# Skip products, third-row copies and row splits in another order at the head of two chunk loops

### What is the reference?

```python
x = x + silu(spectral0(gn(x)) + gn(x) @ W_res + b_res)          # layer 0, both signs of the row frequency
x = x + (spectral1(gn(x)) + gn(x) @ skip_kernel + skip_bias)    # layer 1, real part of a full inverse transform
```

### Which lines change?

`THIRD_BY_ACT` = 2: ScalarE now makes the third rows of g = 0 and g = 1, GpSimd only those of g = 2 and 3 (and it waits for the one before, so that `third` counts in order). `HIGH_BEFORE` = 3: the high part of g = 3 is made after the high split of product n = 1. `LOW_AT` gets another order. In layer 0 skip products 0, 1, 2 stand at t = -8, -4 and 0, number 3 follows the first sum product; before, 0 to 3 stood at t = -8, -6, -4, -2.

```diff
         QG = C // 16
-        LOW_AT = {-S_EARLY: ((0, 0), (1, 0), (0, 1), (0, 2), (1, 1)), 2 - S_EARLY: ((0, 3), (1, 2)), 4 - S_EARLY: ((1, 3),)}
+        THIRD_BY_ACT, HIGH_BEFORE = 2, 3
+        LOW_AT = {-S_EARLY: ((0, 0), (1, 0), (0, 1), (1, 1), (0, 2)), 3 - S_EARLY: ((1, 2), (0, 3)), 4 - S_EARLY: ((1, 3),)}
...
-            for g in range(QG):
+            for g in groups:
                 split(slice(0, R2), g).then_inc(high, 1)
-                if g == 0:
+                if g < THIRD_BY_ACT:
                     split(slice(2 * R2, 3 * R2), g).then_inc(third, 1)
...
-            for g in range(1, QG):
+            for g in range(THIRD_BY_ACT, QG):
                 pool.wait_ge(high, g + 1)
+                pool.wait_ge(third, g)
...
+                SKIP_AT = (-S_EARLY, 4 - S_EARLY, 0)
...
-                        if t in (-8, -6, -4, -2):
-                            skip_product(t // 2 + AHEAD)
+                        if t in SKIP_AT:
+                            skip_product(SKIP_AT.index(t))
...
-                        if AHEAD <= t + AHEAD - 1 < NCH:
+                        if AHEAD - 1 <= t + AHEAD - 1 < NCH:
                             skip_product(t + AHEAD - 1)
...
-                    rows_by_act(Qf, Q16, high, third)
+                    rows_by_act(range(HIGH_BEFORE), Qf, Q16, high, third)
...
                             s_high(s_bank(Sp, Fp, n), K3, 0, Sh, n).then_inc(sh_ready, 1)
+                            if n == 1:
+                                rows_by_act(range(HIGH_BEFORE, QG), Qf, Q16, high, third)
```

More of the change, by code:

```diff
@@ L518, in program, with rows_by_act @@
         QG = C // 16
-        LOW_AT = {-S_EARLY: ((0, 0), (1, 0), (0, 1), (0, 2), (1, 1)), 2 - S_EARLY: ((0, 3), (1, 2)), 4 - S_EARLY: ((1, 3),)}
+        THIRD_BY_ACT, HIGH_BEFORE = 2, 3
+        LOW_AT = {-S_EARLY: ((0, 0), (1, 0), (0, 1), (1, 1), (0, 2)), 3 - S_EARLY: ((1, 2), (0, 3)), 4 - S_EARLY: ((1, 3),)}
         def sixteen(rows, g):
             return rows[:, 16 * g:16 * g + 16]
-        def rows_by_act(Qf, Q16, high, third):
+        def rows_by_act(groups, Qf, Q16, high, third):
             def split(rows, g):
                 return nc.scalar.activation(sixteen(Q16[rows], g)[:, :, 0], sixteen(Qf, g), ACT.Copy, scale=tau[0:R2, 0:1])
-            for g in range(QG):
+            for g in groups:
                 split(slice(0, R2), g).then_inc(high, 1)
-                if g == 0:
+                if g < THIRD_BY_ACT:
                     split(slice(2 * R2, 3 * R2), g).then_inc(third, 1)
         def rows_by_pool(pool, Q16, high, third):
-            for g in range(1, QG):
+            for g in range(THIRD_BY_ACT, QG):
                 pool.wait_ge(high, g + 1)
+                pool.wait_ge(third, g)
                 nc.gpsimd.tensor_copy(sixteen(Q16[2 * R2:], g)[:, :, 0], sixteen(Q16[0:R2], g)[:, :, 0]).then_inc(third, 1)
```

### What did one profiled run look like?

One profiled execution on the slowest core, in us unless ns is written; L12 is line 12 of the kernel. 1 busy time (PEld: TensorE's weight loads), 2 busy tenths in 40 slices (PEclk: granted clock), 3 DMA queues, 4 the chain that ended last, 5 costly groups with the idle time before them and its releaser, 6 DMA issues. The chain is left out here.

```text
span 367.3 us, 7568 instructions; the slowest of 8 cores (356.5 to 367.3 us)
## 1 busy us (share of the span) xinstructions
PE 279.9 (76%) x2932; PEld 176.0 (48%) x2932; DVE 240.0 (65%) x790; ACT 178.1 (49%) x313; POOL 91.7 (25%) x94
## 2 busy tenths in 40 slices
PE   0568866847676689998989999965856788769993
PEld 0112411533232588986767877533425444444441
DVE  0088679937211770466887699887549685987992
ACT  1012511451212844786855655643556366885553
POOL 0000000004000206866869788910102000000000
PEclk9998988996898656999999999989885787998998
DMA  7997999999999941597885884480700069354777
GB/s 198 314 326 260 302 333 334 343 337 326 331 319 343 354 151 62 171 270 246 249 285 177 280 284 161 148 316 3 240 2 0 2 201 368 122 230 202 327 318 304
DMA packets 14232, 87.56 MB, mean 238 GB/s; under 512 B 1812, under 2 KB 2420, under 8 KB 6772
## 3 DMA queue, kind: packets, MB, share of 16 engines
q1 hardware_dynamic: 14196, 87.08, 69.8%
HBM read 68.20 MB, written 18.87 MB: 237 GB/s over the span
## 5 line engine op out<-in xcount | busy, mean ns | idle before, releaser
L1102 POOL TENSOR_TENSOR tiles<-tiles,act_out 128x512 f32<-128x512 f32 x64 | 80.5, 1273 | 32.1 <-ACT act_out L1068 31.6
L995 PE MATMUL Rp<-Wskip,xts 128*128 128x128 f32 x512 | 74.1, 291 | 5.8 <-PEq L599 2.8
L995 PEld LDWEIGHTS Rp<-Wskip,xts 128*128 128x128 f32 x512 | 70.7, 204 | 11.4 <-ACT act_out L1068 5.5
L225 DVE BATCH_NORM_STATS2 bst<-tiles 128x6 f32<-128x64 f32 (+1 forms) x352 | 57.4, 243 | 8.4 <-POOL tiles L1102 8.4
L578 DVE TENSOR_TENSOR S<-Sp,Sh 99x512 f16<-99x512 f32 (+1 forms) x56 | 37.7, 674 | 33.8 <-ACT Sh L571 33.8
L225 DVE BATCH_NORM_STATS2 rows<-tiles 128x6 f32<-128x256 f32 x128 | 42.3, 411 | 25.8 <-DMA tiles<-in_x 25.8
L178 PE MATMUL Yp<-tiles,tab 128*64 128x512 f32 x128 | 36.0, 715 | 24.6 <-DMA Rt<-in_tab_r 13.5
L1068 ACT ACTIVATE act_out<-Rp,itau 128x512 f32<-128x512 f32 x64 | 43.7, 687 | 21.2 <-PE Rp L1007 17.8
L571 ACT ACTIVATE Sh<-Sp,tab 99x512 f16<-99x512 f32 (+1 forms) x56 | 38.3, 687 | 17.3 <-PE Sp L563 15.9
L591 DVE STREAM_TRANSPOSE tiles<-tiles 128x512 f32<-128x512 f32 x64 | 41.1, 680 | 0.0
L1224 PE MATMUL Rp<-tiles,Wskip 32*64 32x512 f32 x512 | 37.0, 691 | 0.8 <-DVE tiles L591 0.8
(11 more groups left out here) (162 smaller groups left out, 285.7 us busy)
## 6 DMA issues: line engine op xcount, KB each, us to landing
tiles<-in_x SPq DMA_DIRECT2D x11, 2048.0 KB, 18.2
xts<-in_xt SPq DMA_DIRECT2D x32, 512.0 KB, 5.0
out<-xts SPq DMA_DIRECT2D x11, 1024.0 KB, 4.9
tiles<-in_fw SPq DMA_DIRECT2D x4, 2048.0 KB, 18.7
more_weights_ahead<-in_fw SPq DMA_DIRECT2D x3, 2048.0 KB, 34.3
S<-in_conv SPq DMA_DIRECT2D x6, 1024.0 KB, 7.5
out<-rows SPq DMA_DIRECT2D x5, 1024.0 KB, 4.8
xts<-in_fw SPq DMA_DIRECT2D x1, 2048.0 KB, 14.6
```

Source lines behind the costliest of these rows:

```text
L225: return nc.vector.bn_stats(bst[:, st, g, :], tiles.rearrange("p t b (w c) -> p (t b w) c", c=C)[:, :, 2 * g:2 * g + 2])
L995: last = nc.tensor.matmul(Rp[ch % BR][:, P * i:P * i + P], xts[:, u % XT, P * wp:P * wp + P], Wskip[:, :], start=i == 0, stop=False)
L1102: nc.gpsimd.tensor_tensor(chunk(ch), chunk(ch), act_out[:, ch % AO, :], ALU.add).then_inc(x1_ready, 1)
```

### How fast was the old version?

| | us |
|---|---|
| median of 2 runs | 370.19 (367.93 to 372.44) |
| the profiled execution | 369.14 |
| its slowest core's span (core 3; the other cores 356.5 to 365.7) | 367.3 |

### What did the forecast say?

TensorE was taken to fill layer 0's head. Gains of 3.3 us there and 0.5 in layer 1 gave 365.3 from 369.14, or 366.4 using the median; 366.0 was named, range 362.9 to 370.0.

### Did it help?

Faster: a run takes 1.6% less time than it did.

The changed kernel takes 364.85 us (median of 11 runs, 361.62 to 367.08), the kernel before beside it 371.83 us (10 runs): a ratio of 0.984, 95% interval 0.979 to 0.989, so 4.2 to 7.7 us faster. A second set of runs gave 0.983 (0.979 to 0.987). Forecast were 366.0 us and a gain of 3.8.

A forecast was written before the change was run, and what follows sets the result against it.

The forecast's parts named there:

- What bounds the head: Layer 0's head: TensorE's work fills the 15.07 us to the first sum product; S work needs about 12.5 where it is free.
- The walk through the S chain: Both heads, new order stepped through with old durations: first sum product 2.8 us sooner in layer 0, 0.5 in layer 1.
- the term of layer 1: Layer 1's head: the sum product starts at 286.1 instead of 286.64, a gain of 0.5 us (bounds 0 and 1.1).
- the sign: Layer 1's head: first sum product 11.9 to 12.0 us behind the first row split, instead of 12.47, would show the forecast right.
- full blocking beside GpSimd: Layer 1's head, by the skill's port rule: low 2 loses all 0.61 us of GpSimd's copy, leaving a gain of 0.3.
- At an unchanged clock 1.4 us: Layer 0's head: the sixth skip product starts at 139.88 instead of 141.31, a gain of 1.4 us without a clock change.
- The clock, the second term: Layer 0: TensorE's clock rises at 137.1 to 139.1 instead of 143.3; gain 3.3 us, the 1.4 included.
- The clock does not rise sooner: Rival, layer 0: the clock rise stays at its time, so the gain is only 1.2 + 0.5 = 1.7 us; chance 0.18.
- The transfers take it back: Rival, layer 0: waiting for input transfers replaces up to all 3.3 us saved, giving 368.6 us (369.7); chance 0.12.
- Skip product 3 in the open, slower: Rival, layer 0: the S chain shortens by less than 1.35 us, so the kernel slows to 370.5 (371.5); chance 0.07.

The follow-up runs named there:

- row order alone: The changed kernel with skip products back at t = -8, -6, -4, -2, keeping the new row splits; ratio to the kernel before 0.994 (0.991 to 0.998).
- skip products alone: The kernel before with skip products at t = -8, -4, 0 and number 3 behind the first sum product, row splits as before; ratio 0.988 (0.984 to 0.992).
- the run with skip product 2 moved: The changed kernel with skip product 2 put behind layer 0's first sum product; ratio to the kernel before 0.995 (0.991 to 0.999).
- the run with extra work: The changed kernel with TensorE products that nothing reads, six ahead of layer 0's head and a fifth skip product inside it; ratio 0.989 (0.981 to 0.997).

### Why was the prediction right or wrong?

**The number: nearer than its terms.** 366.0 against 364.85 us looks like a miss of 1.2. But the forecast was reckoned from 369.14 and 370.19 us, and the kernel before, run beside the changed one, had a median of 371.83. The gain of 3.8 taken from there gives 368.0, so part of the nearness is luck: a base too low and a gain too small. The gain measured is 5.9 us (4.2 to 7.7), of which the terms below account for 4.5.

**What bounds the head: right.** TensorE filled layer 0's head and ScalarE with VectorE would set it at some 12.5 us. The runs split it: row order alone 14.95 us, skip products alone 13.37, both 12.42.

**The walk through the S chain: right within 0.2 us.** Layer 0 was put at 12.29 us and is 12.42; layer 1 at 11.93 and is 12.15. Layer 1 step by step on core 7, counted from its first row split: copies 1 done at 3.56 (walk 3.48), splits 0 and 1 at 6.21 (6.19), split 4 at 9.69 (9.73), split 7 at 12.09 (11.93). Most of the miss lies in the last three splits, where VectorE waits 0.21 us each of the two times it waits for a high split; I had reckoned 0.02. The trace of the kernel before had it already:

```profile
285.89 0.69 DVE L578 TENSOR_TENSOR S<-Rp,Sh 93x512 f16<-93x512 f32 x1 [0.22 <-ACT Sh L571]
```

So the term of layer 1 is 0.3 instead of 0.5 us, and its head of 12.15 us lies outside the 11.9 to 12.0 that I had named as the sign. Low 1 came out at 0.72 and low 2 at 1.15, as read from the earlier trace rows. The 0.3 us that full blocking beside GpSimd would have given came out for this other reason.

**At an unchanged clock 1.4 us: consistent, not measured by itself,** since the clock's rise moved in every kernel whose head of layer 0 got much shorter.

**The clock, the second term: the mechanism right, the size too small.** I had skip product number 6 start 2.8 to 3.8 us sooner and took 3.3; it starts 3.8 us sooner on average (17.06 against 20.84 us behind the first row split), and the gain is 4.2 by chunk 15. (Number 6 is the seventh; the prediction's 1.4 us at an unchanged clock is for number 5, the sixth, and would be 1.2 for number 6.) Two reasons. The rise came 3.1 to 5.6 us behind the start of the gapless stretch (skip product 2, 2.2 us ahead of the first sum product), and I had taken 4.3 to 6.2 from the earlier trace rows. And on most cores the old kernel's clock had not risen yet at skip product 6 (it rose 7.6 us behind the first sum product at the latest; core 3, on which I made the sum, was among the early ones), so its chunks 4 and 5 were slower too. That the rise hangs on what TensorE does, and is not a fixed time behind its fall, was argued in the prediction and is shown by the run with skip product 2 moved: same head, rise 2.4 to 3.0 us later.

On the rule of the Trainium skill (TensorE: Matmul & The Clock Gate, What's actually happening), that activity releases the throttle: the traces bear it out in that the rise moved with TensorE's work. In the heads of both kernels, though, TensorE was busy over nine tenths of the time at 0.50 (12.85 of 13.20 us; 7.73 of 8.00 on core 7), and in the run with extra work, where the clock was at 1.00 and TensorE busy 5.81 of 7.90 us, it fell.

**The rivals.** "The clock does not rise sooner": refuted by all profiles. "The transfers take it back": refuted: TensorE's waits for `xts` in layer 0's pass behind the head come to 0.2 and 1.1 us, mean over the cores, in the changed kernel's two profiles, against 0.7 and 0.9 before (on the slowest core 1.7 against 1.4), and the stretch behind chunk 15 is no longer than before. "Skip product 3 in the open, slower": skip product 3 does stand in the open (132.73 to 134.44), but the head got 2.6 us shorter, well over the 1.35 us from which it would have decided.

**What stays open.** The stretches explain 4.2 + 0.3 = 4.5 us. The two ratios stand for 5.9 us (4.2 to 7.7) and 6.2 us (4.8 to 7.7) of the time before. Averaged over the cores instead of the slowest, the executions compared in the second set give 365.6 and 360.3 us, 5.3 less. So 0.8 us is left on the average core and 0.6 to 0.9 more on the slowest. The same is seen with the row order alone (2 us by the ratio, 0.6 by the stretches). Two profiles each of a kernel whose stretches behind the heads vary by 2 us cannot place it. What varies there can be said: behind layer 1's head the granted clock rises after 4 to 5 us, then falls back to 0.50 time and again; in all it is at 0.50 for 14.2 to 18.0 us, mean over the cores of a profile. Over all 13 profiles and 8 cores the stretch is 0.47 us longer for each us at 0.50, with a correlation of 0.96. Whether the changed kernel meets fewer of these falls is not shown (14.2 and 18.0 us before, 14.6 and 15.5 changed).

### What carries over to other kernels?

A head in which one engine is full and the others wait is shortened by moving out work that is needed only later, into the time in which that engine must wait anyway; then the order on the other engines matters, and did not before (0.1 us against 0.95 here). Walk the new order with durations from the old trace before running it: for the change it was good to 0.2 us of 12, for two of its variants (skip products alone, three third-row copies on ScalarE) the expectation was off by 0.5 to 0.6. What the move did to TensorE's clock was, by the reckoning, worth more than the move: of 4.2 us in layer 0, 1.4 are the estimate at an unchanged clock. With the gapless stretch of skip and sum products begun 2.2 us later and the head unchanged, the clock rose 2.4 to 3.0 us later.

### What did the runs show of the hardware that I had not expected?

With TensorE kept at work ahead of the head the clock stayed at 1.00 for 6.2 to 10.8 us of it, and then fell to 0.50 among S and skip products, though none of TensorE's waits in the head was longer than 1.3 us. A copy that reads a float16 source of 528 elements twice (1056 out) took 442 ns (median of four) where two plain ones took 0.50 us from the start of the first to the end of the second, so the repeated read costs VectorE no speed. A low part beside one GpSimd copy of 0.61 to 0.63 us takes 1.15 to 1.21 us wherever it stands, 0.43 to 0.45 more than alone.
